# Row normalisation of two layer norms: GpSimd in place of VectorE inside the attention loop

### Which function is being tuned?

```python
def _layernorm(x, axis=-1, eps=1e-05):
    m = jnp.mean(x, axis=axis, keepdims=True)
    v = jnp.var(x, axis=axis, keepdims=True)
    return (x - m) / jnp.sqrt(v + eps)

# cross attention, 16 heads of 64, keys and values from ctx (8, 120, 256)
x = x + xattn(_layernorm(x), ctx, ctx, mask, Wq, bq, Wk, bk, Wv, bv, Wo, bo)
# mixture of 8 experts, top 2, plus a shared expert scaled by 0.1
x = x + ffn(_layernorm(x), Wg, W1, b1, W2, b2, Ws1, bs1, Ws2, bs2)
```

### What does the change do?

In the loop the rows of both norms are made by GpSimd, right behind its reciprocal root, with the same operation. VectorE keeps the sums and the statistics, and waits before it writes statistics until GpSimd has read those of the norm before. The first norm of group 0 and the second norm of group 3 stay with VectorE.

```diff
@@ gpsimd
+                def normalize(done, stat, src, dst):
+                    pool.wait_ge(s["dv_rs"], stat + 1)
+                    for t in range(GT):
+                        nc.gpsimd.tensor_scalar(dst(t), src(t), mv[:, t, 0:1], rstd[:, t:t + 1],
+                                                ALU.subtract, ALU.mult).then_inc(s[done], 1)
+
...
                     if g and p == 1:
                         rsqrt(ln2_stat(g - 1))
+                        normalize("ln2", ln2_stat(g - 1), lambda t: xall[:, (g - 1) * GT + t, :], lambda t: xrows[:, (g - 1) * GT + t, 0:C])
                     if g + 1 < G and p in (2, 3):
                         pool.wait_ge(s["xg_in"], 16 * (g + 2))
                         add_bo(g + 1, p - 2)
                     if g + 1 < G and p == 4:
                         rsqrt(ln1_stat(g + 1))
+                        normalize("ln1", ln1_stat(g + 1), lambda t: xg[:, t, :], lambda t: xg[:, t, :])
@@ vector
                     if g and p == 1:
                         ln2_sums(g - 1, range(GT))
+                        dve.wait_ge(s["ln1"], GT * (g + 1))
                         statistics(ln2_stat(g - 1))
-                    if g and p == 2:
-                        ln2(g - 1)
...
                     if g + 1 < G and p == 4:
                         sums(x_tile, range(2, GT))
+                        if g:
+                            dve.wait_ge(s["ln2"], GT * g)
                         statistics(ln1_stat(g + 1))
-                    if g + 1 < G and p == 5:
-                        dve.wait_ge(s["xbo"], 2 * (g + 2))
-                        normalize(x_tile, "ln1", ln1_stat(g + 1), x_tile)
...
                     ln2_sums(G - 1, range(2 * h, 2 * h + 2))
+                dve.wait_ge(s["ln2"], GT * (G - 1))
                 statistics(ln2_stat(G - 1))
                 ln2(G - 1)
```

### What did one profiled run look like?

One profiled execution on the slowest core, in us unless ns is written; L12 is line 12 of the kernel. 1 busy time (PEld: TensorE's weight loads), 2 busy tenths in 40 slices (PEclk: granted clock), 3 DMA queues, 4 the chain that ended last, 5 costly groups with the idle time before them and its releaser, 6 DMA issues.

```text
span 737.9 us, 13199 instructions
## 1 busy us (share of the span) xinstructions
PE 666.2 (90%) x4657; PEld 581.0 (79%) x4657; DVE 262.5 (36%) x608; ACT 306.3 (42%) x1046; POOL 230.8 (31%) x254
## 2 busy tenths in 40 slices
PE   1899999999999998999627999999999999999993
PEld 1677697778778866988515998999999999999992
DVE  3358628762884476437102230111111111111110
ACT  3276716652764376364104334333333424233330
POOL 3065305430542163463770000212121222222121
PEclk9999999999999999999857999999999999999998
DMA  8091100010001001300831114687777777776640
GB/s 286 22 289 29 46 1 1 1 46 1 2 2 58 1 1 58 115 1 2 308 108 46 58 55 108 197 218 223 199 215 215 223 202 218 208 207 199 165 125 3
DMA packets 48491, 82.35 MB, mean 112 GB/s; under 512 B 6220, under 2 KB 35692, under 8 KB 48300
## 3 DMA queue, kind: packets, MB, share of 16 engines
q10 hardware_dynamic: 15392, 42.70, 18.2%
q1 hardware_dynamic: 25788, 30.00, 13.0%
q0 software_dynamic: 7248, 8.81, 6.9%
HBM read 65.56 MB, written 16.84 MB: 112 GB/s over the span
## 4 chain that ended last, share of the span: by engine, by line
PE 78%; DVE 10%; issue 6%; ACT 4%; DMA 1%; POOL 1%; DVEq 0%; ACTq 0%; POOLq 0%
PE bank_s L1131 19%; PE bank_m L1145 18%; PE bank_s L955 4%; PE bank_o L983 4%; ACT pr L770 3%; PE bank_m L209 2%; PE bank_m L211 2%; PE bank_m L210 2%; DVE pT L498 2%; PE bank_t L209 2%; PE bank_t L967 2%; PE bank_t L210 2%; PE bank_t L211 2%; PE bank_q L209 2%; PE bank_s L950 2%
## 5 line engine op out<-in xcount | busy, mean ns | idle before, releaser
L867 ACT ACTIVATE hbT<-bank_s,b_col 128x128 f32<-128x128 f32 x312 | 89.0, 368 | 179.2 <-PE bank_s L1131 166.0
L1145 PE MATMUL bank_m<-we,hbT 128*128 x624 | 141.2, 379 | 0.9 <-DVE yb L718 0.9
L1145 PEld LDWEIGHTS bank_m<-we,hbT 128*128 128x128 f32 x624 | 115.5, 190 | 15.3 <-issue 1.2
L331 POOL TENSOR_TENSOR pr<-pr,rsum 128x480 f32<-128x480 f32 x64 | 63.7, 995 | 150.1 <-DVE rsum L491 150.1
L770 ACT ACTIVATE pr<-bank_s,nmax 128x120 f32<-128x120 f32 x256 | 88.2, 371 | 48.2 <-DVE nmax L487 48.2
L718 DVE TENSOR_TENSOR yb<-bank_m,b_bc 128x256 f32<-128x256 f32 x39 | 16.5, 424 | 222.5 <-PE bank_m L1145 222.5
L419 POOL TENSOR_TENSOR nop<-nop 128x1 f32<-128x1 f32 x39 | 7.1, 183 | 266.4 <-DVE yw L723 266.4
L1131 PEld LDWEIGHTS bank_s<-xsT,w1b 128*128 128x128 f32 x608 | 70.8, 192 | 2.5 <-issue 1.5
L1131 PE MATMUL bank_s<-xsT,w1b 128*128 128x128 f32 x608 | 71.0, 275 | 1.3 <-ACT xsT L873 1.3
L420 POOL DMA_INDIRECT out_dram<-yw,xs x39 | 61.0, 1563 | 6.6 <-POOL nop L419 6.4
L842 ACT ACTIVATE xg<-bank_s,bias_t 128x512 f32<-128x512 f32 x32 | 22.0, 687 | 83.6 <-PE bank_s L211 78.8
(11 more groups left out here) (234 smaller groups left out, 1329.8 us busy)
## 6 DMA issues: line engine op xcount, KB each, us to landing
w1b<-in_L_ffn_W ACTq DMA_DIRECT2D x18, 1024.0 KB
wq_raw<-in_L_ffn_W ACTq DMA_DIRECT2D x9, 1024.0 KB
wo_raw<-in_L_ffn_W ACTq DMA_DIRECT2D x9, 1024.0 KB
we<-in_L_ffn_W SPq DMA_DIRECT2D x8, 1024.0 KB, 7.0
slots<-padrow SPq DMA_DIRECT2D x1, 5167.5 KB, 24.7
xs<-slots ACTq DMA_DIRECT2D x36, 132.5 KB, 2.5
xg<-in_x SPq DMA_DIRECT2D x4, 512.0 KB, 4.3
out_dram<-xall SPq DMA_DIRECT2D x4, 512.0 KB
```

Of the source, the lines that this page charges most:

```text
L331: nc.gpsimd.tensor_tensor(pt, pt, rsum[:, n % 2, h, :].rearrange("p (t a) -> p t a", a=1).broadcast_to([P, GT, SK]), ALU.mult).then_inc(s[ ...
L867: last = nc.scalar.activation(hbT[:, i % 2, f, :], bank_h[h][:, c * P:(c + 1) * P], ACT.Silu, bias=b1_col[:, i % 2, f:f + 1])
L1145: last = nc.tensor.matmul(bank_y[:, 0:C], hbT[:, i % 2, f, :], we2[:, bass.ds(slot, 1), f, :].rearrange("p a c -> p (a c)"), start=f == 0, ...
```

### How fast was the old version?

| what | value |
|---|---|
| median of 3 runs | 738.65 us (737.97 to 740.11) |
| the profiled execution's own time | 739.73 us |
| its span | 737.9 us |
| TensorE busy | 666.2 us (90%) |
| VectorE busy | 262.5 us (36%) |
| ScalarE busy | 306.3 us (42%) |
| GpSimd busy | 230.8 us (31%) |
| mean granted TensorE clock | 0.964 of full speed |
| L331 `scale`, GpSimd, 128x480, two tensors | 64 times, mean 995 ns |
| L310 `add_row`, GpSimd, 128x512, two tensors | 8 times with `bs_bc`, mean 1287 ns |
| L446 rows of a norm, VectorE, 128x256, into `xg` | 16 times, 396 to 1358 ns |
| L446 rows of a norm, VectorE, 128x256, into `xrows` | 16 times, 381 to 1379 ns |

### What did the forecast say?

TensorE was taken to set the pace through attention, with VectorE now and then holding it up. 738.65 - 3.0 = 735.65 us, with a few tenths perhaps lost to late scalings, gave 735.8 us; range 733.8 to 739.8 us.

### Did it help?

Slower: a run takes 0.70% more time than it did.

| | before | with the change |
|---|---|---|
| median of 20 runs | 738.33 us | 743.54 us |
| ratio to before (95% interval) | | 1.0070 (1.0051 to 1.0089) |
| the profiled execution's own time | 739.73 us | 740.92 us |
| its span | 737.9 us | 739.1 us |
| VectorE busy | 262.5 us | 245.9 us |

The kernel became slower by 0.7%, 738.33 x 0.0070 = 5.2 us. The two profiled executions differ by only 1.2 us, but the attention loop with the change began 2.0 us earlier (34.65 instead of 36.65 us), before any moved instruction; from the maxima of its first turn to those of its last it took 254.85 instead of 250.24 us, 4.6 us more. So the two spans alone would hide most of what the change did inside the loop.

What follows compares the result with a forecast made beforehand.

Steps and rivals of the forecast that it cites:

- The gain from VectorE: Head pair p == 2, three groups: moving 3.00 us of rows off VectorE gives back about 1.0 us each, 3.0 us total.
- What was added: GpSimd behind each root: four row tiles ahead of the softmax scaling, at most 0.65 us each, fitting barely in 0.70 us.
- the deadline: p == 2 stretch: root ends 116.12 us, TensorE turns scaled tiles from 120.91 us; two scalings leave 0.70 us per tile.
- The halving: GpSimd's row tile: 1.29 us for adding 512 columns from two tensors became at most 0.65 us for 256 from one.
- The way to the other side: GpSimd tile at 1.3 us delays each p == 2 turning 2.4 us, 7.2 us total, giving about 742.9 us; chance slower 0.13.
- The first norm: Rows at p == 5: logits keep TensorE busy, so no gain counted; more room for GpSimd's tiles behind that root.

### Why was the prediction wrong?

The prediction was 735.8 us: 3.0 us gained on VectorE and next to nothing lost on GpSimd. The measured time was 743.54 us.

**The main cause of the loss.** The change puts four row tiles on GpSimd ahead of the softmax scaling of the next pair of heads. They take 4.84 us, and GpSimd takes its instructions in program order: the first scaling of that pair had its input at 117.13 us and began at 120.66 us, behind them. TensorE stood idle 1.41 us in each of three groups until the scaled tiles came, and 1.7 us in group 0 behind the first norm: 6.0 us in all of a wait that the kernel before did not have. It is shown by order alone: with exactly the same work on GpSimd, but the scaling between the second and the third tile, the wait was gone and the kernel took 735.58 us, where the change on the same chip took 742.19 us and the kernel before 739.01 us. It is also shown from the other end: row tiles of the same shape added on GpSimd, with VectorE keeping its own, made the kernel slower by 0.95%. Below, a turn is the time from the maxima of one head pair to those of the next, and turn 2 begins with the pair p == 2.

**The gain from VectorE: right in size.** The prediction said that the head pair with the second norm would fall from 7.0 to its neighbour's 6.0 us, three times, 3.0 us in all. Turn 2 fell from 7.01 to 6.00 us with the change. But it fell to 6.00 us too where VectorE kept its rows and GpSimd only got extra ones: with GpSimd's scaling pushed back, VectorE's four rows took 1.96 us in place of 3.00. The gain shows where TensorE does not wait for GpSimd: with the scaling between the second and the third tile, turns 2 and 3 together fell from 13.01 to 12.15 us in groups 1 and 2 and from 12.99 to 12.02 in group 3, 2.7 us in all.

**What was added: right place, wrong size. This is the step that failed.** The prediction found the deadline (scaling done before TensorE turns at 120.9 us) and allowed 0.70 us for each tile. It then put a tile at no more than 0.65 us, by halving an addition of 512 columns from two tensors (1.29 us). It measured 1.22 us. The halving missed both parts of the price: 128 columns took 0.79 us and 256 took 1.22 us, and a straight line through these two widths gives, as an estimate, (1.22 - 0.79) / 128 = 3.4 ns for a column, more than the addition's 1.29 us / 512 = 2.5 ns for all of its time, and 2 x 0.79 - 1.22 = 0.36 us that do not shrink with the width. The deadline itself was a little too strict, since it asked for both scalings before the first turning: with tiles of 128 columns, above the 0.70 us allowed, the second scaling ended 0.36 us after the turning began, and TensorE did not wait. An operation with two per-row operands and two arithmetic steps on GpSimd was not priced by any row; a row of another operation was stretched to it. The Trainium skill, "GPSIMD Engine Reference", section "4.1 Engine selection", puts one-input operations on GpSimd at roughly line rate. This trace does not agree: the same tile took GpSimd 1.22 us and VectorE, at its fastest, 0.38 us.

**The way to the other side: right mechanism, and its number close partly by luck.** The prediction named GpSimd's tile at 1.3 us, with the turning held up by it, as the strongest way to lose and priced it at 742.9 us; the kernel took 743.54 us. It deserved more than the chance it got, since the sum met its own deadline by only 0.05 us a tile, on an estimate. Its terms were less exact: it reckoned 3 x 2.4 = 7.2 us lost to the second norm, 4.2 us net of the gain. Against the kernel with the scaling in between, turns 2 and 3 lost 1.7, 1.7 and 1.4 us, 4.8 in all, and against the kernel before, the gain included, 0.8 + 0.8 + 0.4 = 2.1 us. The rest of the measured loss came from places to which it gave nothing, group 0 among them, or is open.

**The first norm: wrong for group 0.** The prediction counted nothing for it and saw more room behind its root, from a look at group 1, where the logits keep TensorE busy. Group 0 has no logits, and GpSimd and TensorE of the kernel before show less room there, (71.35 - 66.84 - 1.98) / 4 = 0.63 us for a tile, which not even the estimate of 0.65 us meets:

```profile
65.82 1.02 POOL L307 TENSOR_TENSOR rstd<-vareps,mhalf 128x4 f32<-128x4 f32 x1
...
71.35 1.09 PE L967 MATMUL bank_t<-ident,pr 128*120 128x128 f32 x8
```

With the change turn 5 of group 0 fell from 7.03 to 5.96 us, and the queue took more in the next: turns 5 to 7 went from 21.60 to 23.11 us in one execution of the change and to 21.83 us in another, which had no stretch of lower clock there. With the first norm alone on GpSimd the kernel took 0.27% more (interval 0.02 to 0.52%), though turns 5 to 7 of group 0 took only 0.2 us more in its profiled execution.

**What stays open.** The turns explain 2.7 to 4.1 us of the loss (the loop without the two turns that make the logits, whose length goes with the clock, in two executions of the change); the runs show 5.2 us in the first series and 3.2 in a second one on the chip of the kernel with the scaling in between. In the first series 22 recorded executions of the change fall in two lots: ten with a mean granted clock of 0.960 to 0.962 and a median of 741.0 us, twelve with 0.953 to 0.958 and 745.4 us. In group 0 the wait of TensorE was followed by a stretch at the lower clock in one profile and not in another. So the lower clock goes with a part of the loss, but no execution of 745 us was profiled, and whether the queue makes such stretches more frequent is not shown. That the clock is the whole cause is excluded twice. In a second profiled execution of the change turns 3 of groups 1 to 3 take 7.83, 7.81 and 7.37 us, against 6.00 before, at a granted clock of 1.00. And of the executions of the second series with a mean granted clock of 0.960 or more, the median is 738.5 us for the kernel before (21 of 23), 741.8 us for the change (7 of 10) and 734.8 us with the scaling in between (10 of 12).

### What carries over to other kernels?

Before work goes to an engine with idle time, look at what stands behind it in that engine's order and when its reader wants it: here GpSimd was 31% busy, and 4.8 us in one piece ahead of a short operation that TensorE waits for turned a gain of 3 us into a loss of 3 to 5 us. Cut the piece, and put the urgent operation in the middle. When the sum fits by a few hundredths of a microsecond on the price of an operation that no row shows, give the loss at least as much chance as the gain, and look for the narrowest deadline in every group, not in one: here group 0 left 0.63 us for a tile and group 1 left 0.70.

### What did the runs show of the hardware?

- GpSimd's `tensor_scalar` with two per-row operands: 1.21 to 1.23 us for 128x256 float32, 0.78 to 0.80 us for 128x128.
- VectorE's `tensor_scalar` on the same tile took 383 ns at least and 740 ns in the median in group 1 of the kernel before, where GpSimd ran a scaling and an addition (each with two tensor inputs) at the same time; four of them took 3.00 us. With GpSimd running its own `tensor_scalar` (one tensor input) beside them instead, four took 1.96 us. About a third of what VectorE seemed to spend on the rows thus depended on what GpSimd ran beside them. The Trainium skill, "SBUF — State Buffer", section "Who interferes with whom", says that VectorE in a 2-port mode and GpSimd exclude each other for a whole instruction, and that `tensor_scalar` can be in such a mode. The tiles of up to 1.38 us beside the scaling and the addition (1.06 and 1.33 us) fit that. Beside GpSimd's `tensor_scalar` of 1.23 us, one behind the other, the longest tile of VectorE was 0.69 us, which is not what waits of a whole instruction would give; what GpSimd's instruction does differently was not tried.
- The same wait of TensorE, 1.4 us in group 0, was followed by a stretch at the lower clock (mean granted clock 0.60 over 4 us) in one execution and by none in another (1.00).
- A turn with the logits took 8.1 to 8.2 us at a granted clock of 1.00, and 9.0 to 9.8 us at 0.82 to 0.90.
